# Four layers of attention on one core: heads in the order of w_out, a re-placed opening, and the outputs of two quads of heads in one PSUM bank

### What does this kernel compute?

```python
x = x + _L0_conv_ref(_gn(x), L0_conv_w_in, L0_conv_w_qk, L0_conv_w_out, L0_conv_rel_bias)
x = x + _L1_conv_ref(_gn(x), L1_conv_w_qkv, L1_conv_w_out, L1_conv_b_out)
x = x + _L2_conv_ref(_gn(x), L2_conv_w_qkv, L2_conv_w_out)
x = x + _L3_conv_ref(_gn(x), L3_conv_Wq, ..., L3_conv_sigma)

# the attention of layer 1, one head of 16 (d = 16, 256 tokens)
scores = jnp.einsum('bhqd,bhkd->bhqk', q, k) * SCALE
attn = jax.nn.softmax(scores, axis=-1)
o = jnp.einsum('bhqk,bhkd->bhqd', attn, v)
o = o.transpose(0, 2, 1, 3).reshape(b, h, w, HEADS * HEAD_DIM)
return o @ w_out + b_out
```

### Which lines change?

Four things are changed.

- The heads of layers 1 and 2 are worked on in the order `head(n)`: the quads of a pair take the even and the odd ones of eight heads. The transposed-back outputs then stand in the order of the rows of w_out, and `w1_out`, `w2_out` and `w_out0` load with one DMA each in place of eight, eight and four.
- The values of two quads go to the two halves of one bank. There is one transpose of 128x512, one reciprocal and one multiplication for a pair of quads in place of two of each.
- In the opening, VectorE sets the ones of `k_st[1]` alone, through a float32 view; GpSimd sets those of `k_st[2]`, later. The high parts of unit 0 all load from the sync queue, the middle parts and k's low part from ScalarE's.
- TIMES, LAGS, LOAD_AT and FILLS have new numbers throughout (only some are shown). There are 792 fills in place of 653; 113 of them in place of 18 stand before the first scores. FIRST_FILLS is 40 in both.

```diff
+def head(n):
+    return 8 * (n // 8) + 2 * (n % QUAD) + n // QUAD % 2
...
             quad = (j - LAG) // per_quad
-            out += [("values", u, quad), ("normalise", u, quad)]
+            out.append(("values", u, quad))
             if quad % 2:
-                out.append(("turn_back", u, quad // 2))
+                out += [("normalise", u, quad // 2), ("turn_back", u, quad // 2)]
...
 FILLS = {
-    ("proj", 1, "xr"): 6, ("gn_mean", 2): 1, ("proj", 1, "qk"): 11, ("scores", 0, 1): 3, ("scores", 0, 2): 13,
+    ("gn_mean", 1): 23, ("proj", 0, "xr"): 24, ("proj", 0, "qk"): 15, ("proj", 0, "v"): 5, ("gn_mean", 2): 8,
+    ("proj", 1, "xr"): 23, ("proj", 1, "qk"): 15, ("scores", 0, 0): 6, ("scores", 0, 1): 3, ("scores", 0, 2): 9,
...
+        def k_ones(i):
+            return k_st[i][KROWS:KROWS + MROWS, :, :].rearrange("p h n -> p (h n)").bitcast(F32)
...
-                    for dst, src in (*by_quad(w1_out_sb, w1_out), (col_bias[:, 0, :], b1_out)):
+                    for dst, src in ((w1_out_sb[:], tiles(w1_out)), (col_bias[:, 0, :], b1_out)):
...
-                    for side in ((0,) if u == 0 else (0, 1) if layer_of(u) == 0 else (item[2],)):
+                    for side in ((0, 1) if layer_of(u) == 0 else (item[2],)):
                         if kind == "split1":
                             stack(u, side, (0,), high_done, n_split1[item])
                         else:
-                            stack(u, side, (1,), mid_done, n_split2[item])
-                            stack(u, side, (2,), low_done, n_split2[item])
+                            if u:
+                                stack(u, side, (1,), mid_done, n_split2[item])
+                            if u or side == 0:
+                                stack(u, side, (2,), low_done, n_split2[item])
...
                     if u == 0:
                         pool.wait_ge(l0_loaded, 16 * 3)
...
+                        pool.wait_ge(big_done, TT)
+                        pool.memset(k_ones(2), TWO_ONES).then_inc(k_ones_done, 1)
+                        pool.wait_ge(k_ones_done, 2)
...
-                    pool.tensor_tensor(o_pair[(n - 1) // 2 % 2][:, :, (n - 1) % 2, :], token[:, :, 0:D],
-                                       inv[:].broadcast_to([P, TOK // QROWS, D]), ALU.mult).then_inc(o_scaled, 1)
+                    pool.tensor_tensor(o_pair[(n - 1) % 2][:].rearrange("p c s d -> p s c d"), token[:, :, :, 0:D],
+                                       inv[:].broadcast_to([P, 2, TOK // QROWS, D]), ALU.mult).then_inc(o_scaled, 1)
...
                     copy(dst, src).then_inc(high_done, 1)
-                    if u == 0:
-                        act.wait_ge(high_done, 1)
-                        k_rows(0)
...
                         if u == 0:
                             act.wait_ge(mid_done, 1)
-                            k_rows(1)
+                            stack_rows(0, 1)
+                            stack_rows(1, 1)
                             act.wait_ge(low_done, 1)
-                            k_rows(2)
+                            stack_rows(1, 2)
...
-            for i in range(1, NSTACK):
-                v.memset(k_st[i][KROWS:KROWS + MROWS, :, :], 1.0).then_inc(k_ones_done, 1)
+            v.memset(k_ones(1), TWO_ONES).then_inc(k_ones_done, 1)
...
-                    v.transpose(token[:].rearrange("p c r -> p (c r)"), o_ps[(n - 1) % 2][:, 0:TOK]).then_inc(o_free, 1)
+                    v.transpose(token[:].rearrange("p s c r -> p (s c r)"), o_ps[(n - 1) % 2][:, :]).then_inc(o_free, 1)
                     dve.wait_ge(o_free, n)
-                    v.reciprocal(inv[:], token[:, :, D:D + 1]).then_inc(inv_done, 1)
+                    v.reciprocal(inv[:], token[:, :, :, D:D + 1]).then_inc(inv_done, 1)
...
-                    if n > 2:
-                        pe.wait_ge(o_free, n - 2)
+                    pair, half = (n - 1) // 2, (n - 1) % 2 * TOK
+                    if pair > 1:
+                        pe.wait_ge(o_free, pair - 1)
                     pe.wait_ge(exp_done, first + per_quad - 1)
-                    vv, o = v_sb[turn_of(u) % NSTACK], o_ps[(n - 1) % 2]
+                    vv, o = v_sb[turn_of(u) % NSTACK], o_ps[pair % 2]
```

More of the change, by code:

```diff
@@ L228 @@
[L228 to L233, removed]
@@ L305 @@
[L305 to L310 removed]
+    "gn_stats": {0: [-269.92], 1: [77.03], 2: [221.65], 3: [249.13], 4: [3089.31], 5: [5265.18], 6: [7315.53],
+        7: [9843.04], 8: [12168.71], 9: [13733.1], 10: [15883.13], 11: [18377.29], 12: [20267.98], 13: [21881.75],
+        14: [23454.41], 15: [25290.27]},
@@ new lines @@
+    "gn_mean": {0: [-236.11], 1: [83.75], 2: [623.81], 3: [1250.33], 4: [3214.46], 5: [5445.98], 6: [8145.99],
+        7: [11232.84], 8: [13022.74], 9: [15246.79], 10: [17284.47], 11: [18773.29], 12: [21165.47], 13: [22342.56],
+        14: [24302.07], 15: [25359.49]},
+    "gn_rstd": {0: [1.64], 1: [412.86], 2: [976.54], 3: [1597.96], 4: [3922.08], 5: [5917.35], 6: [8199.65],
+        7: [11374.65], 8: [13049.19], 9: [15381.28], 10: [17996.47], 11: [18968.72], 12: [21725.92], 13: [23491.92],
+        14: [24673.91], 15: [25507.98]},
@@ new lines @@
+    "gn_apply": {0: [198.66], 1: [680.35], 2: [1428.44], 3: [1864.68], 4: [4076.69], 5: [5984.29], 6: [8646.67],
+        7: [11758.6], 8: [13354.28], 9: [15900.99], 10: [18263.66], 11: [19647.28], 12: [22401.72], 13: [23743.63],
+        14: [25129.68], 15: [25803.87]},
+    "proj": {0: [218.36, 309.19, 309.2], 1: [681.29, 709.47, 752.92], 2: [1691.37, 1894.87, 2028.53],
[11 rows of a table added]
+    "scores": {0: [1091.66, 1214.95, 1215.76, 1228.63, 1405.89, 1462.44, 1535.88, 1536.2],
[15 rows of a table added]
+    "max_parts": {0: [1261.72, 1654.27], 1: [2323.39, 3011.62], 2: [3612.58, 4457.93], 3: [4947.28, 5992.8],
+        4: [6608.19, 8020.03], 5: [9495.05, 11145.99], 6: [11989.56, 13584.29], 7: [14681.2, 15841.34],
+        8: [16760.48, 17406.53], 9: [18373.75, 19174.79], 10: [21079.92, 21937.72], 11: [22841.7, 23439.19]},
@@ new lines @@
+    "maxrows": {0: [1304.42, 1695.41], 1: [2343.4, 3048.76], 2: [4121.28, 4464.51], 3: [5313.14, 6507.79],
+        4: [6677.21, 8213.75], 5: [9499.35, 11328.81], 6: [12180.34, 13620.59], 7: [14695.35, 15860.6],
+        8: [16924.62, 17850.94], 9: [18714.31, 19543.6], 10: [21414.06, 21979.83], 11: [22852.08, 23539.78]},
+    "exp": {0: [1675.48, 1686.12, 1743.17, 1827.87, 2211.08, 2234.28, 2355.48, 2356.21],
[15 rows of a table added]
+    "values": {0: [2276.56, 2537.75], 1: [3832.24, 4308.19], 2: [5258.3, 5876.34], 3: [7293.19, 7504.91],
[4 rows of a table added]
@@ new lines @@
+    "normalise": {0: [2593.05], 1: [4587.9], 2: [5919.5], 3: [7871.6], 4: [8742.74, 11060.4], 5: [11391.37, 12803.88],
+        6: [13938.12, 15203.76], 7: [17161.58, 17820.31], 8: [19162.96, 19986.49], 9: [21159.5, 21554.53],
+        10: [22724.58, 23025.87], 11: [24905.1, 25128.4]},
+    "turn_back": {0: [2602.7], 1: [4637.6], 2: [6285.48], 3: [7941.75], 4: [9443.05, 11112.14], 5: [11880.95, 13047.74],
+        6: [14774.18, 15327.71], 7: [17177.71, 17889.36], 8: [19513.52, 20110.83], 9: [21411.77, 21598],
+        10: [22772.45, 23159.02], 11: [24970.35, 25154.37]},
@@ new lines @@
+    "out": {0: [2885.25], 1: [4814.76], 2: [6616.45], 3: [8433.01], 4: [11360.24], 5: [13258.24], 6: [15806.36],
+        7: [18223.41], 8: [20148.12], 9: [21705.24], 10: [23310.48], 11: [25226.64]},
+    "v_middle": {8: [15862], 9: [17500.05], 10: [20873.8], 11: [22283.56]},
+    "v_store": {12: [23865.79], 13: [24043.25], 14: [26750.46], 15: [26805.2]},
+    "v_columns": {12: [23880.27], 13: [25481.22], 14: [26802.72], 15: [26852.73]},
+    "axial_scores": {12: [23623.94], 13: [24079.7], 14: [25336.46], 15: [26630.38]},
@@ L313 @@
+    "axial_turn": {12: [24160.97], 13: [25347.94], 14: [26653], 15: [26963.57]},
+    "axial_rows": {12: [24334.57], 13: [25496.89], 14: [27017.04], 15: [27442.2]},
+    "axial_cols": {12: [24690.76], 13: [25817.17], 14: [27126.08], 15: [27459.66]},
+    "axial_out": {12: [26675.9], 13: [26697.1], 14: [27656.15], 15: [27774.89]},
+}
+BIAS_ROWS = (-473.09, -325.52)
+LOAD_AT = (1187.75, 1873.38, 1914.79, 2201.86, 4485.87, 2962.54, 7155.96, 17333.98)
 LAGS = {
-    "tensor": {"values": 70.497},
-    "vector": {"axial_cols": 34.157, "axial_out": 257.497, "axial_scores": 0.645, "axial_turn": -211.503,
-        "exp": -22.058, "gn_apply": -33.984, "gn_mean": 0.645, "gn_stats": 19.859, "normalise": -62.314,
-        "out": 1.871, "proj": -21.51, "scores": -22.032, "split1": -28.086, "turn_back": -39.399},
@@ new lines @@
+    "vector": {"axial_cols": 345.126, "axial_out": 333.013, "axial_scores": -4.974, "axial_turn": -285.179,
+        "exp": 4.514, "gn_apply": -160.961, "gn_mean": -4.974, "gn_stats": -50.023, "normalise": -36.687,
+        "out": -31.212, "proj": 15.47, "scores": 0.192, "split1": -72.379, "turn_back": -23.816},
+    "scalar": {"axial_rows": 156.948, "axial_scores": 245.265, "axial_turn": 150.068, "bias_rows": 56.814,
```

(122 more changed lines are left out.)

62 lines of the change are left out of this document (13 added, 49 removed), and 94 rows, old and new, of the table TIMES.

### What does the profiler show before the change?

The page is one execution under the profiler, slowest core; times in us unless marked ns, Lnnn a source line. Parts: engine busy times, 40 slices in busy tenths (PEclk is TensorE's granted clock), DMA queues, the critical chain, the costliest instruction groups (busy, mean ns, idle before and its releaser), DMA issues.

```text
span 311.3 us, 8112 instructions
## 1 busy us (share of the span) xinstructions
PE 286.2 (92%) x3091; PEld 228.1 (73%) x3091; DVE 217.9 (70%) x477; ACT 153.5 (49%) x279; POOL 102.8 (33%) x212
## 2 busy tenths in 40 slices
PE   7288979898979999999998999999999999999995
PEld 4266865775747777777786776678878888888885
DVE  6873988788949856786786876668578646854541
ACT  3213054364624486585394766757645645625120
POOL 6112202148511582294492341425252300201000
PEclk9559999999979999999999999999999999999999
DMA  4743713025550060033042161554353020100312
GB/s 122 212 165 100 226 47 95 15 62 152 154 160 8 2 186 19 4 104 101 3 132 74 43 196 48 145 154 125 111 164 89 4 71 34 37 0 34 103 67 69
DMA packets 32302, 28.32 MB, mean 91 GB/s; under 512 B 4280, under 2 KB 30816, under 8 KB 32264
## 3 DMA queue, kind: packets, MB, share of 16 engines
q1 hardware_dynamic: 31032, 27.25, 30.0%
q10 hardware_dynamic: 1232, 0.56, 0.7%
HBM read 8.68 MB, written 2.12 MB: 35 GB/s over the span
## 4 chain that ended last, share of the span: by engine, by line
PE 78%; DVE 6%; issue 5%; DMA 3%; SPq 2%; ACT 2%; POOL 2%; ACTq 2%; POOLq 0%
PE m_ps L1314 12%; PE o_ps L1416 9%; PE o_ps L1255 8%; PE s_ps L1342 6%; PE m_ps L1321 6%; PE t_ps L1383 6%; PE m_ps L1438 4%; PE m_ps L1450 3%; PE s_ps L1351 3%; PE t_ps L1388 3%; DMA k_st<-low 3%; SPq L719 2%; PE m_ps L1476 2%; DVE k_st L1017 2%; PE m_ps L1467 2%
## 5 line engine op out<-in xcount | busy, mean ns | idle before, releaser
L975 ACT ACTIVATE prob<-t_ps,lift 128x512 f32<-128x512 f32 x128 | 83.8, 683 | 54.8 <-DVE t_ps L1136 26.4
L1128 DVE TENSOR_REDUCE neg_max<-s_ps 128x2 f32<-128x512 f32 x96 | 62.9, 682 | 17.4 <-PE s_ps L1342 17.1
L1255 PE MATMUL o_ps<-idle_bf 128*128 128x104 bf16 x653 | 52.3, 211 | 0.0
L1314 PE MATMUL m_ps<-xn,w_sb 128*128 128x256 f32 x192 | 45.8, 383 | 0.6 <-issue 0.6
L1255 PEld LDWEIGHTS o_ps<-idle_bf 128*128 128x128 bf16 x653 | 41.4, 98 | 6.6 <-issue 1.6
L1342 PE MATMUL s_ps<-k_st,q_st 96*128 96x256 bf16 x192 | 36.3, 275 | 3.9 <-DMA k_st<-low 3.8
L1314 PEld LDWEIGHTS m_ps<-xn,w_sb 128*128 128x128 f32 x192 | 34.8, 190 | 5.3 <-issue 0.7
L1416 PE MATMUL o_ps<-prob,v_sb 128*32 128x256 f32 (+2 forms) x768 | 36.4, 318 | 0.3
L1383 PE MATMUL t_ps<-q_st,k_st 98*128 98x256 bf16 x192 | 35.1, 273 | 0.3 <-ACT prob L975 0.2
L845 POOL TENSOR_TENSOR o_pair<-o_turned,inv_sum 128x128 f32<-128x128 f32 x40 | 16.0, 402 | 56.7 <-DVE inv_sum L1145 56.3
L1416 PEld LDWEIGHTS o_ps<-prob,v_sb 128*32 128x32 f32 x768 | 18.2, 110 | 10.4 <-issue 4.4
(11 more groups left out here) (115 smaller groups left out, 460.3 us busy)
## 6 DMA issues: line engine op xcount, KB each, us to landing
q_st<-high SPq DMA_DIRECT2D x24, 128.0 KB
k_st<-high SPq DMA_DIRECT2D x24, 128.0 KB
w_sb<-in_w SPq DMA_DIRECT2D x3, 768.0 KB, 5.2
q_st<-mid SPq DMA_DIRECT2D x16, 128.0 KB
k_st<-mid SPq DMA_DIRECT2D x16, 128.0 KB
bias_kq<-bias_dram SPq DMA_DIRECT2D x1, 1536.0 KB, 8.3
x_in<-in_x SPq DMA_DIRECT2D x4, 256.0 KB, 3.5
q_st<-low SPq DMA_DIRECT2D x8, 128.0 KB
```

What stands on the lines that cost most here:

```text
L975: nc.scalar.activation(prob[(n - 1) % NPROB][:], t_ps[(n - 1) % 2][:, :], ACT.Exp, scale=SCALE, bias=lift[:]).then_inc(exp_done, 1)
L1128: v.tensor_reduce(out=neg_max[turn_of(u) % 2][:, :, j], in_=s_ps[(n - 1) % 2][:, :].rearrange("p (q k) -> p q k", q=2), axis=AX.X, op=ALU. ...
L1255: mm(o_ps[(quad - 1) % 2][:, 512 - FILL_COLS:512], idle_bf[:], idle_bf[:, 0:FILL_COLS], start=False, stop=True, skip_group_check=True)
L1314: ins = mm(bank[:, et * TOK:(et + 1) * TOK], w[:, ct, col + et * P:col + (et + 1) * P], xu[:, ct, :], start=ct == 0, stop=ct == CT - 1)
```

### What were the times without the change?

| what | value |
|---|---|
| time, median of 3 runs (lowest to highest) | 310.56 us (309.82 to 311.31) |
| the profiled execution: its own time, its span | 313.15 us, 311.3 us |
| busy: TensorE, VectorE, ScalarE, GpSimd | 286.2, 217.9, 153.5, 102.8 us |
| mean granted TensorE clock | 0.967 |
| chain of waits, share of TensorE | 78% |
| fills (L1255) | 653 matmuls, 52.3 us busy, which overlap one another |
| transposes of a quad's outputs (L1143) | 40, 17.5 us busy, 438 ns each |
| reciprocals of a quad's sums (L1145) | 40, 8.1 us busy |
| transposes back (L1153) | 20, 8.7 us busy |

### What did the forecast say?

It took TensorE to pace the kernel from 40 us to the end. Opening gain 8.5 us, less 2.0 for fills, plus about 1 from fewer stalls: 310.6 - 7.5 = 303.1 us; predicted 303.0, 8 in 10 between 298.5 and 307.5.

### Faster or slower?

Change in run time: -4.2%.

The new kernel takes 298.85 us (median of 4 runs, 297.23 to 302.8) beside 310.94 us of the kernel before (4 runs, 309.82 to 313.43). The ratio is 0.958, with a 95% interval from 0.950 to 0.967; it leaves one disturbed run of the new kernel (302.8 us) out. The profiled execution took 298.6 us, its span is 296.7 us beside 311.3. The execution before that was profiled took 313.15 us, 2.2 us above its median, so the two profiles lie 14.6 us apart and the medians 12.1; in which stage those 2 us lie was not shown.

What follows compares the result with a forecast made beforehand.

Steps and rivals of the forecast that it cites:

- the remaining 6.5 us: Whole kernel: the opening's 8.5 us gain less 2.0 us for added fills behind the first scores, claimed to reach the end.
- fewer stalls in layer 0: Layer 0: fewer stalls were claimed to gain about 1 us more, on top of the remaining 6.5 us.
- The sum: Whole kernel: 8.5 us from the opening, less 2.0 us for fills, plus about 1 us from layer 0: 7.5 us gained.
- The fills: Behind the first scores: 44 more fills than before, at 1.10 us for 24, claimed to cost 2.0 us.
- The merged steps: VectorE over the run: merged transposes and reciprocals were claimed to shorten nothing by themselves, only making waits less likely.
- The opening: Opening: four terms of 5, 1, 1 and 1.5 us, claimed to gain 8.5 us together.
- The memsets and the first sum: Opening: with shorter and moved memsets VectorE's first group sum starts near 4 us, not 9.61; 5 us counted.
- Image 1's sums out of the way: Opening: image 1's sums no longer stand between image 0's mean and its projections; 1 us gained.
- The clock: Opening, 10 to 20 us: new fills bring part of a stretch at granted clock 0.50 to full clock; 1 us gained.
- The moved issues: Opening: ScalarE's three high-part issues, 2.27 us long, go to another queue; 1.5 us gained, net of more issues behind.
- The risk I named: Opening: 95 added fills miss the gaps, run at half clock, cost 8 us; later fills add 2 us: 312.6 us.

### Why was the prediction right in its direction and short in its size?

I forecast 303.1 us, a gain of 7.5 us, and a chance of 0.88 for faster. The direction was right. The gain is 12.1 us by the medians and 4.2% by the ratio, which is 13 us of 310.9.

**The main cause.** Two things made the gain. All profiles are cut at the first matmul of the first attention scores: 29.3 us in the kernel before, 22.3 us in the new one. The thing I left out lies behind that cut and is the sync queue, which issues the loads in order: the new order of heads lets the three output weights load with 3 DMAs in place of 20. With that alone the kernel before took 306.14 us in place of 311.63, and its time from the first scores to the end fell from 282.0 to 273.6 us. With the pieces put back into the new kernel it took 307.13 us in place of 298.85 (0.977 and 0.958 of the time before). The other is the opening, 7.0 us shorter in the profile, of which the shortened and moved memsets alone gave 4.9. With both small edits in the kernel before, and none of the new order, fills or merged steps, the time was 302.31 us beside 311.94, about three quarters of the gain.

**The step that failed: "Since the rest is TensorE's time, the remaining 6.5 us should reach the end, and about 1 us more from fewer stalls in layer 0."** I took a TensorE that is full between 140 and 180 us for one that is full from 40 us on. In the 58.7 us behind the first scores it was idle for 5.7 us, and its granted clock was 0.85 between 90 and 100 us. Eight issues of some 0.66 us each stood ahead of the parts of q and k in one queue, and two units came late by it. With each weight in one load the 6.2 us of TensorE's idle time between 40 and 100 us fell to 0.3 and the clock stayed at 1.00 between 80 and 100 us. I had read the DMAs' disappearance in the diff and given it no term. The sum had a net loss of 1 us behind the first scores; measured is a gain of 7.6.

**The fills.** I charged the 44 fills that the new kernel has more behind the first scores with 2.0 us. The new kernel leaves 274.4 us there, the kernel before with single loads and moved memsets, and with its old fills, 274.2. So no cost of 2 us is seen. TensorE was busy for 267.5 us there in the new kernel and for 265.6 us in the other, so the added work took up idle time. The fills were not taken out alone, and what the new order and times gave back is not separated from them.

**The merged steps.** I gave the merged transposes and reciprocals no term. With them in halves again the profile has 274.3 us behind the first scores, and the new kernel has 274.4; this holds. The timed runs alone could not have told it: they were 4.3 us slower, which the trace places ahead of the first quad.

**The opening: 8.5 us forecast, 7.0 measured.** Term by term:

- The memsets and the first sum, 5 us: moved alone they made the first scores 4.9 us earlier (29.29 to 24.37). Right.
- Image 1's sums out of the way, 1 us: wrong. The chain of the new kernel still has both of them, 0.57 us at 8.17 and 0.60 us at 8.74. I took the order of the table of times for the order in which VectorE meets them.
- The clock, 1 us: undersized, as the fills brought the whole stretch from 10 to 20 us to 1.00. With the memsets alone moved the high parts were copied at 15.97 us, in the new kernel at 14.10, 1.9 us earlier, as two projections take 1.1 us each and not 2.06. With the added fills left out of the new kernel the granted clock there is 0.62, and the first scores come 4.3 us later; only about 2 us of that is the clock, and the rest stands behind a late load of k's low part.
- The moved issues, 1.5 us: oversized. The middle parts were ready 3.6 us earlier than with the memsets alone, of which 1.9 is the clock. But five issues follow on ScalarE's queue and not three, and unit 1's xr was copied only 2.3 us earlier (19.69 against 22.01). That leaves 0.4 us for the issues.

**The risk I named** was that the opening fills would not fit into their gaps and run at half clock. In the new kernel's profile they ran at a granted clock of 1.00. In the profile of the new kernel with its merged steps in halves again, 24 of them took 2.1 us in place of 1.1, behind bias rows that were slow already, and the opening was 4.2 us longer. The slow bias rows cost the kernel before with moved memsets 1.9 us (24.4 against 26.3 us to the first scores), without any new fills. So at most the other 2.3 us are the fills' part of the 8 us that I named.

Two places of the Trainium skill bear on this. The page "DMA: Bandwidth & Descriptors", section "Issuing engines are not separate DMA queues", says that starting DMAs from several engines saves only the time it takes to initiate them, "which is usually small relative to the DMA itself". Here it was not small: in the kernel before, the eight 32 KB pieces of a weight took 5.39 and 5.29 us to issue. In one piece the same 256 KB took 0.47 us to issue, and the new kernel's three loads of that size landed in a median of 4.6 us. The page "VectorE: DVE Perf Modes", section "Zero memsets can be issued as uint32 (trn2)", says that a memset costs by the element and not by the byte. The trace agrees: the same two rows of ones took 3.47 us as 4096 bf16 elements and 1.76 us as 2048 float32 elements, and here the value is not zero but a float32 whose halves are two bf16 ones.

### What carries over to other kernels?

Look for a queue on the chain in each stage by itself, and count issues, not bytes: a weight cut in pieces costs the loads that stand behind it in the queue, and a layout that lets it load whole may be worth more than the arithmetic that it was chosen for. To judge a change with several parts, cut each profile at an event that all variants share; here that told a 4 us accident of the opening from an effect, which timed medians did not. A wait of the pacing engine can cost more than its length: look at the granted clock behind it. Where two queues carry loads for the same consumer, see what large transfer a late small one will fall behind; this was seen once here.
